# A two-layer graph attention kernel: attention vector in PSUM, two slots for tile sums, and part of the first loop's VectorE work on GpSimd

### Which function is being tuned?

```python
def gatv2(x, src, dst, Ws, bs, Wd, bd, attn):
    H, D = attn.shape
    fs = (x @ Ws + bs).reshape(-1, H, D)
    fd = (x @ Wd + bd).reshape(-1, H, D)
    e = jax.nn.leaky_relu(fs[src] + fd[dst], 0.2)
    logits = jnp.einsum('ehd,hd->eh', e, attn)
    m = jax.ops.segment_max(logits, dst, num_segments=N)
    ex = jnp.exp(logits - m[dst])
    denom = jax.ops.segment_sum(ex, dst, num_segments=N)
    alpha = ex / denom[dst]
    out = jax.ops.segment_sum(alpha[:, :, None] * fs[src], dst, num_segments=N)
    return jax.nn.elu(out)

h = jnp.maximum(_layernorm(x), 0.0)
g = gatv2(h, src, dst, W1s, b1s, W1d, b1d, attn1)
h = layer_norm(g + h, ln1_w, ln1_b)
out = layer_norm(gatv2(h, src, dst, Wos, bos, Wod, bod, attno), lno_w, lno_b)
return x + out
```

### What was edited?

In the first loop the attention vector is copied once into PSUM (column 2048 on) and read from there; the second loop's products read it there too. The tile sums take turns in two PSUM slots in place of three. GpSimd adds the eight side columns of edges 2 and 3 into the columns that VectorE then reduces together with the products (rows of 97 columns a head), and GpSimd subtracts the maximum. VectorE's first addition of the next tile stands before the maximum of this one. TensorE's fold of the next tile stands ahead of the first edge of this one. Source gathers are issued one after each edge's sum, in place of two after every second one. Some scratch areas in PSUM move to other banks (left out below).

```diff
@@ -271,6 +270,9 @@
         idx_ready = sem("idx_ready")
         rows_in_a = [[sem(f"rows_in_a{l}_{r}") for r in range(RING)] for l in range(2)]
         rows_in_b = [[sem(f"rows_in_b{l}_{r}") for r in range(RING)] for l in range(2)]
+        side_ready = sem("side_ready")
+        a_up = sem("a_up")
+        quad_max = sem("quad_max")
         dlt_ready = [sem(f"dlt_ready{l}") for l in range(2)]
         exp_done = [sem(f"exp_done{l}") for l in range(2)]
         prod3_ready = sem("prod3_ready")
...
@@ -303,7 +305,7 @@
         y_stored = sem("y_stored")
         heads = (H1, 1)
-        PER = (6, 4)
+        PER = (3, 4)
         FOLD = 6
         ORDER = ((0, 1, 3, 2), (0, 1, 2, 3))
         ROWS = [((0, P),)] * (NC - 1) + [((0, NLAST - 1), (NLAST - 1, NLAST))]
...
@@ -345,6 +347,13 @@
             return fflat[:, c * D:(c + 1) * D] if c < RING else zflat[:, (c - RING) * D:(c - RING + 1) * D]
+
+        A_PS = 2048
+        z97 = z[:, 2:G, :].rearrange("p j (h n) -> p j h n", h=H1)
+
+        def heads_of(ap, H):
+
+            return ap.rearrange("p (h d) -> p h d", h=H)
         def gmx(l):
...
@@ -492,11 +501,11 @@
             for t in range(QT):
                 po.indirect_dma_start(srcq[:, t, :], None, src_win,
                                       bass.IndirectOffsetOnAxis(ap=e0i[:, t:t + 1], axis=0)).then_inc(srcq_in, 16)
-            def sources(l, t, u, half):
-                for j in (2 * half, 2 * half + 1):
-                    po.indirect_dma_start(gring[:, u, j, :], None, fs_table[l],
-                                          bass.IndirectOffsetOnAxis(ap=srcq[:, t, j:j + 1], axis=0))\
-                        .then_inc((rows_in_a, rows_in_b)[half][l][u], 16)
+            def source(l, t, u, j):
+
+                po.indirect_dma_start(gring[:, u, j, :], None, fs_table[l],
+                                      bass.IndirectOffsetOnAxis(ap=srcq[:, t, j:j + 1], axis=0))\
+                    .then_inc((rows_in_a, rows_in_b)[j // 2][l][u], 16)
             def destinations(l, t, u):
                 po.indirect_dma_start(fring[:, u, :], None, fd_table[l],
...
@@ -509,14 +518,29 @@
                     po.wait_ge(tbl_stored[k], stored_count(l, k, NC))
                 po.wait_ge(idx_ready, 1)
                 for t in range(2):
-                    sources(l, t, t, 0)
-                    sources(l, t, t, 1)
+                    for j in range(G):
+                        source(l, t, t, j)
                 for k in range(4):
                     po.wait_ge(tbl_stored[k], stored_count(l, k, 2 * NC))
                 for t in range(RING):
                     destinations(l, t, t)
-                sources(l, 2, 2, 0)
-                sources(l, 2, 2, 1)
+                for j in range(G):
+                    source(l, 2, 2, j)
+
+            def side_columns(t):
+
+                u = t % RING
+                po.wait_ge(rows_in_a[0][u], (t // RING + 1) * 48)
+                po.wait_ge(rows_in_b[0][u], (t // RING + 1) * 32)
+                nc.gpsimd.tensor_tensor(z97[:, :, :, D // H1], gring[:, u, 2:G, D:ROW], bc(fring[:, u, D:ROW], 1, 2),
+                                        ALU.add).then_inc(side_ready, 1)
+
+            def shifted(t):
+
+                u = t % RING
+                po.wait_ge(quad_max, t + 1)
+                nc.gpsimd.tensor_tensor(dlt[:, u, :, :], lgt[:, :, :], bc(gmax[:, t, :], 1, G), ALU.subtract)\
+                    .then_inc(dlt_ready[0], 1)
             def weigh3(t):
...
@@ -528,19 +552,27 @@
             for l in range(2):
                 first_gathers(l)
-                for t in range(RING, QT):
+                if l == 0:
+                    side_columns(0)
+                for t in range(QT):
                     u = t % RING
-                    po.wait_ge(dlt_ready[l], t - (RING - 1))
-                    destinations(l, t, u)
+                    more = t + RING < QT
                     if l == 0:
-                        weigh3(t - RING)
-                    po.wait_ge(sum_mm[l], (t - RING) * G + 2)
-                    sources(l, t, u, 0)
-                    po.wait_ge(sum_mm[l], (t - RING) * G + 4)
-                    sources(l, t, u, 1)
-                if l == 0:
-                    for t in range(QT - RING, QT):
+                        shifted(t)
+                    if more:
+                        if l == 0:
+                            po.wait_ge(side_ready, t + 1)
+                        else:
+                            po.wait_ge(dlt_ready[1], t + 1)
+                        destinations(l, t + RING, u)
+                    if l == 0:
                         weigh3(t)
+                        if t + 1 < QT:
+                            side_columns(t + 1)
+                    if more:
+                        for at, j in enumerate(ORDER[l]):
+                            po.wait_ge(sum_mm[l], t * G + at + 1)
+                            source(l, t + RING, u, j)
                 cb = combine_views(heads[l])
...
@@ -595,7 +627,7 @@
             def save(l, t, u):
                 act.wait_ge(sum_mm[l], (t + 1) * G)
-                b = 2 * u
+                b = 2 * (u % 2)
                 row = vres[:, ds(t, 1), :].rearrange("p a n -> p (a n)")
                 nc.scalar.activation(row[:, 0:HALF], ps[:, b, 0:HALF], ACT.Copy)
                 nc.scalar.activation(row[:, HALF:ROW], ps[:, b + 1, 0:HALF], ACT.Copy).then_inc(sum_saved[l], 1)
...
@@ -621,17 +653,17 @@
                 for k in range(4):
                     act.wait_ge(tbl_stored[k], stored_count(l, k, 2 * NC))
                 weigh(l, 0, 0)
-                for t in range(1, RING):
-                    weigh(l, t, t)
+                for t in range(1, SIX):
+                    weigh(l, t, t % RING)
                     save(l, t - 1, t - 1)
-                with act.Fori(1, LOOPS) as i:
-                    for u in range(RING):
-                        weigh(l, i * RING + u, u)
-                        save(l, i * RING + (u - 1), (u - 1) % RING)
-                for t in range(LOOPS * RING, QT):
+                with act.Fori(1, QT // SIX) as i:
+                    for k in range(SIX):
+                        weigh(l, i * SIX + k, k % RING)
+                        save(l, i * SIX + (k - 1), (k - 1) % SIX)
+                for t in range(QT // SIX * SIX, QT):
                     weigh(l, t, t % RING)
-                    save(l, t - 1, (t - 1) % RING)
-                save(l, QT - 1, (QT - 1) % RING)
+                    save(l, t - 1, (t - 1) % SIX)
+                save(l, QT - 1, (QT - 1) % SIX)
                 cb = combine_views(heads[l])
                 act.wait_ge(w_arg, l + 1)
...
@@ -879,7 +911,7 @@
             step(nc.vector.tensor_copy(items[0:1, 0:ITEMS, 1], chunkof[0:1, :]))
             step(tt(items[0:1, 0:ITEMS, 0], iota_lo[0:1, 0:ITEMS], chunkof[0:1, :], ALU.subtract))
             pick(rel, dstq[:, :], float(P))
-            nc.vector.memset(redu[:, :, :], 0.0).then_inc(prep_done, 1)
+            nc.vector.memset(neglog[:, :, :], 0.0).then_inc(prep_done, 1)
             def pad_slots():
...
@@ -888,88 +920,81 @@
                 step(tt(srcf, srcf, mask[:, :, :], ALU.mult))
                 tt(srcq[:, :, :], srcq[:, :, :], srcf, ALU.add).then_inc(idx_ready, 1)
-            def logits(l, t, u, trip, first=False):
-
-                H = heads[l]
-                per = PER[l]
-                base = t * per
-                k = [0]
-
-                def mark(ins):
-                    k[0] += 1
-                    ins.then_inc(loop_step[l], 1)
-                    return k[0]
-
-                def need(count):
-                    ve.wait_ge(loop_step[l], base + count)
-
-                def pair(half, wide):
+            def first_pair(t, u, trip):
+
+                ve.wait_ge(rows_in_a[0][u], (trip + 1) * 48)
+                tt(z[:, 0:2, :], gring[:, u, 0:2, :], bc(fring[:, u, :], 1, 2), ALU.add).then_inc(loop_step[0], 1)
+
+            def logits_by_head(t, u, trip, first=False, last=False):
+
+                base = t * PER[0] + 1
+                ve.wait_ge(loop_step[0], base)
+                two = z[:, 0:2, 0:D]
+                nc.vector.scalar_tensor_tensor(two, two, 0.0, bc(psf[:, A_PS:A_PS + D], 1, 2), ALU.max, ALU.mult)\
+                    .then_inc(z_ready, 1)
+                ve.wait_ge(rows_in_b[0][u], (trip + 1) * 32)
+                two = z97[:, :, :, 0:D // H1]
+                tt(two, gring[:, u, 2:G, 0:D].rearrange("p j (h d) -> p j h d", h=H1),
+                   bc(heads_of(fring[:, u, 0:D], H1), 1, 2), ALU.add).then_inc(loop_step[0], 1)
+                ve.wait_ge(loop_step[0], base + 1)
+                nc.vector.scalar_tensor_tensor(two, two, 0.0, bc(heads_of(psf[:, A_PS:A_PS + D], H1), 1, 2),
+                                               ALU.max, ALU.mult).then_inc(loop_step[0], 1)
+                ve.wait_ge(loop_step[0], base + 2)
+                ve.wait_ge(side_ready, t + 1)
+                if not first:
```

(174 more changed lines are left out.)

### Where does the old version spend its time?

How to read it: one execution, slowest core, us unless ns; L and a number is a source line. 1 busy time by engine, 2 the same in 40 slices (tenths; PEclk the granted TensorE clock), 3 DMA queues, 4 the chain that set the end, 5 groups by cost and what they waited for, 6 DMA issues and landing times.

```text
span 1233.2 us, 15005 instructions
## 1 busy us (share of the span) xinstructions
PE 1023.2 (83%) x4289; PEld 667.7 (54%) x4290; DVE 997.8 (81%) x1505; ACT 561.2 (46%) x1525; POOL 674.8 (55%) x552
## 2 busy tenths in 40 slices
PE   6996688888888888886994998599998998998970
PEld 4553556666555555553884554244444444446860
DVE  6753899999999999998886844699999999993238
ACT  2000477777777777775004000266555556660012
POOL 1276488888888888881000020377777777740014
PEclk9998699999999999998997999699999999998995
DMA  7224377777667767751005032388888888860001
GB/s 265 104 58 157 111 206 197 196 200 197 196 191 195 201 197 196 200 183 77 1 0 198 33 104 103 129 261 266 264 266 261 260 267 265 265 195 34 0 26 63
DMA packets 46661, 203.05 MB, mean 165 GB/s; under 512 B 9190, under 2 KB 9816, under 8 KB 46376
## 3 DMA queue, kind: packets, MB, share of 16 engines
q0 software_dynamic: 35776, 170.96, 46.6%
q1 hardware_dynamic: 10856, 31.73, 7.0%
HBM read 190.43 MB, written 12.23 MB: 164 GB/s over the span
## 4 chain that ended last, share of the span: by engine, by line
PE 42%; DVE 29%; issue 18%; ACT 6%; DMA 2%; POOL 1%; DVEq 1%; ACTq 0%; SPq 0%; POOLq 0%
PE ps L1194 13%; DVE z L909 13%; PE ps L1326 11%; PE ps L1285 10%; DVE z L957 7%; PE ps L1295 5%; ACT gring L593 3%; DVE lgt L927 1%; DVE lgt L931 1%; ACT dlt L589 1%; PE ps L1329 1%; POOL gring L497 1%; DMA gring<-fs_table,srcq 1%; DVE gmax L934 1%; DMA fring<-fd_table,dstrow 1%
## 5 line engine op out<-in xcount | busy, mean ns | idle before, releaser
L497 POOL DMA_INDIRECT gring<-fs_table,srcq x344 | 431.8, 1255 | 302.2 <-DMA fs_table<-vres 163.0
L1285 PE MATMUL ps<-gring,ident 128*128 128x388 f32 x1376 | 499.7, 502 | 87.7 <-POOL gring L525 36.8
L1285 PEld LDWEIGHTS ps<-gring,ident 128*128 128x128 f32 x1376 | 249.2, 191 | 297.9 <-POOL gring L525 61.7
L585 ACT ACTIVATE gring<-gring 128x96 f32<-128x96 f32 x1032 | 278.8, 360 | 1.4
L909 DVE TENSOR_TENSOR z<-gring,ps 128x1540 f32<-128x1540 f32 x86 | 151.1, 1756 | 29.4 <-PE ps L1295 29.4
L909 DVE TENSOR_TENSOR z<-gring,fring 128x1552 f32<-128x1552 f32 x86 | 153.5, 1785 | 17.0 <-DMA fring<-fd_table,dstrow 11.7
L962 DVE SCALAR_TENSOR_TENSOR z<-z,a 128x770 f32<-128x770 f32 x172 | 158.5, 959 | 1.5
L957 DVE SCALAR_TENSOR_TENSOR z<-z,a 128x1536 f32<-128x1536 f32 x86 | 152.3, 1771 | 2.9
L1326 PE MATMUL ps<-vres,gring 128*128 x564 | 146.7, 401 | 4.0 <-DVE gring L1061 3.5
L502 POOL DMA_INDIRECT fring<-fd_table,dstrow x86 | 110.3, 1282 | 71.2 <-DMA fd_table<-vres 29.0
L593 ACT ACTIVATE gring<-gring,dlt 128x776 f32<-128x776 f32 x172 | 147.9, 930 | 1.4
(11 more groups left out here) (215 smaller groups left out, 832.5 us busy)
## 6 DMA issues: line engine op xcount, KB each, us to landing
gring<-fs_table,srcq POOLq DMA_INDIRECT x344, 4.7
fs_table<-vres SPq DMA_DIRECT2D x10, 388.0 KB, 2.4
fd_table<-vres SPq DMA_DIRECT2D x10, 388.0 KB, 2.5
gring<-in_L_gnn_W1s_dram SPq DMA_DIRECT2D x1, 2304.0 KB, 10.2
vres<-in_L_gnn_W1d_dram SPq DMA_DIRECT2D x1, 2304.0 KB, 18.2
gring<-in_L_gnn_Wos_dram SPq DMA_DIRECT2D x1, 2304.0 KB, 11.9
vres<-in_L_gnn_Wod_dram SPq DMA_DIRECT2D x1, 2304.0 KB, 17.3
h_saved<-vres SPq DMA_DIRECT2D x1, 1920.0 KB, 8.9
```

The lines of the kernel that those rows point to most:

```text
L497: po.indirect_dma_start(gring[:, u, j, :], None, fs_table[l], bass.IndirectOffsetOnAxis(ap=srcq[:, t, j:j + 1], axis=0))\
L585: last = nc.scalar.activation(part, part, ACT.Copy, scale=gring[:, u, j, D + h:D + h + 1])
L1285: last = mm(ps[:, 2 * u + hf, 0:HALF], ident[:, :], gring[:, u, j, hf * HALF:(hf + 1) * HALF], start=(at == 0), stop=(at == G - 1), skip_g ...
```

### How fast was the old version?

| what | value |
|---|---|
| time, median of three runs | 1236.3 us |
| the profiled execution's own time / its span | 1234.92 us / 1233.2 us |
| VectorE (DVE) busy, whole span | 81% |
| TensorE matmuls (PE) busy, whole span | 83% |
| first loop, 400 to 500 us: DVE / PE / GpSimd (POOL) / ScalarE (ACT) busy | 95.55 / 88.73 / 86.33 / 74.16 us |
| the same stretch: instructions of DVE (9 to a tile) | 90 |
| granted TensorE clock there | 1.00 |

### Faster or slower?

Run time went up by 4.4%.

The changed kernel took 1290.87 us (median; 1284.33 to 1295.55, 4 runs) against 1236.56 us: a ratio of 1.0437, 95% interval 1.0388 to 1.0486. The profiled execution took 1295.55 us, with a span of 1293.5 us, which is 60.3 us more than before.

What follows compares the result with a forecast made beforehand. The prediction took a ring of waits through GpSimd's subtraction to bound the first loop at 10.5 us a tile against 10.0: 0.5 x 42 = 21 us more, nothing for the second loop, so 1257 us, range 1230 to 1270.

Steps and rivals of the forecast that it cites:

- the direction: Whole kernel: slower, 1257 us, with chance 0.75 for slower, 0.07 for same and 0.18 for faster.
- the ring: First loop: waits from one GpSimd subtraction through ScalarE, TensorE and last gather to the next, 10.4 to 10.5 us a tile.
- the size: First loop: 10.5 us a tile against 10.0 before, 0.5 x 42 = 21 us more in all.
- The last gather takes 0.95 us, being unblocked: First loop, last step before the next subtraction: GpSimd's source gather counted at its unblocked time, 0.95 us.
- held gathers: First loop: some gathers held back as one of 1.61 us was, so 10.5 us taken from 10.4 to 10.5.
- VectorE alone would allow 9.4 to 9.5 us: First loop: with side-column addition (0.39 us) and subtraction (0.19 us) off VectorE, its work alone sets 9.4 to 9.5 us a tile.
- its other side: First loop: ring closes faster than its parts say, VectorE sets the tile, time near 1214 us; chance of faster 0.18.
- The second loop gains and loses nothing: Second loop: keeps its instructions and its limit, two PSUM slots suffice, so nothing was counted.

### Why the prediction had the direction and the ring, but under half of the size

The main cause is that GpSimd was given two duties on which ScalarE and VectorE wait, the subtraction of the maximum and the addition of the side columns, and that both stand in its program behind gathers that wait for TensorE's sum of an earlier tile. So each closes a ring: a chain of waits that leads from one tile's work through the other engines to the same work of a later tile, and whose length sets the pace. Four kernels that differ only in who does these two duties, the rest of the change in all of them, show it:

| subtraction of the maximum | side columns | time, us | a tile of the first loop, us |
|---|---|---|---|
| GpSimd | GpSimd (the change) | 1290.9 | 11.17, and 12 times 12.42 |
| VectorE | GpSimd | 1283.4 | 10.0 to 10.8 and 12.5 to 12.8 by turns |
| GpSimd | VectorE | 1284.6 | 11.32 |
| VectorE | VectorE | 1215.4 | 9.44, 9.44, 9.93 |

The kernel before took 1236.6 us. Either duty alone costs 68 to 69 us against having both on VectorE, and the two together 75 us: each closes a ring of its own over the waiting engines, and with one gone the other binds. The rest of the change (the vector in PSUM, the earlier addition, the fold put first, two slots) gains 21 us.

Of the 75 us, 44 come with a gather of GpSimd that is held by an addition of VectorE. With both duties left on GpSimd and one input of VectorE's second addition taken from PSUM in place of SBUF (which leaves out the destination rows of edges 2 and 3, so that kernel serves for timing alone) the time was 1247.0 us. The other 32 us are what the rings cost without this hold.

Point by point:

- *The subtraction closes a ring over subtraction, exponential, products, three edges, and last gather, and this is longer than the tile before.* Right. The trace of the changed kernel shows the ring to the end: 4.97 us from the subtraction until TensorE starts on the second product, 4.18 for three edges, 0.27 to the gather, 1.74 for the gather and 0.02 to the next subtraction, 11.18 in all. The first three of these the prediction had within 0.15 us each (4.9, 4.3 and 0.27).
- *The last gather takes 0.95 us, being unblocked.* This is the step that failed. The gather took 1.74 us in the tiles of 11.17 us, because VectorE's second addition, both of whose inputs lie in SBUF, ran beside it. In the kernel with one of these inputs in PSUM the gather took 0.94 us and the tile 10.38 us, which is what the predicted terms give. The prediction had allowed up to 0.1 us a tile for held gathers, as if the hold came by chance. But a ring repeats with the same phases: in 27 of the 39 tiles between the first and the last two the same gather met the same addition, and in the other twelve the gather ahead of it did. The price of 0.95 us was read from one gather of the second loop. In the first loop of the kernel before, the trace had a mean of 1.44 us (300 to 500 us):

```profile
L497 POOL DMA_INDIRECT gring<-fs_table,srcq x80 | 115.3, 1442 | 22.1 <-issue 22.1
```

- *TensorE's clock.* The prediction gave it no term and no reason for that. The mean granted clock in the first loop was 0.95, where it had been 0.99, and twelve tiles took 12.42 in place of 11.17 us. Ten of the twelve had a granted clock of 0.86; the other two had 1.00, so the clock is not the whole cause. What all twelve share is the hold: the third gather was late, met the second addition and took 1.62 to 1.87 us in place of 0.94, and the last gather still had to follow, 0.30 + 0.95 = 1.25 us more. With the side columns on VectorE and the subtraction on GpSimd twelve tiles had a granted clock of 0.85 and took 11.3 to 11.5 us, hardly more than the 11.32 of the others.
- *The size.* The 39 tile distances that are left when the first and the last two are taken off took 394.8 us before and 450.6 us after. Of these 55.8 us, 10 are the ring without the hold (39 x 0.26, from 10.38 against 10.12 a tile, the mean before), 31 the held last gather (39 x 0.79) and 15 the tiles in which the third gather was held (12 x 1.25). The prediction had 21 us, all for the ring, with 10.5 against 10.0 us a tile: that term was about twice too large, which hid a part of what the hold was missing.
- *VectorE alone would allow 9.4 to 9.5 us.* Not shown, and probably too long. Without the two duties VectorE was busy 9.0 us a tile (376.4 us in the 42 tile distances of the changed kernel's first loop), and no kernel ran at that limit. The kernel with both duties on VectorE took 9.6 us a tile on the mean and 1215.4 us in all. That this is close to the 1214 us that the prediction gave for its other side is luck: there the ring was to close faster with the duties on GpSimd, while here it was opened.
- *The second loop gains and loses nothing.* Nearly right: 318.7 us before, 316.6 after. The attention vector in PSUM is not what made the difference: with the vector back in SBUF it was 316.5.
- The prediction did not name the second ring, through the side columns. It changed little of the time, as the table shows, but it spoils a repair that moves only the subtraction back (1283.4 us). Putting the next tile's subtraction ahead of the last gather, still on GpSimd, is no repair either: the kernel took 1283.3 us, for then the subtraction itself was held (1.48 in place of 0.26 us) and a gather too (2.13 in place of 0.94).

What stays open: why the granted clock fell in some tiles and not in others. In the changed kernel TensorE had been idle 1.7 and 0.55 us of each tile while it waited for products, but it had been so in tiles that no fall followed as well. Why the third gather was late in the two long tiles at a granted clock of 1.00 is open too; the kernel with one input in PSUM has longer tiles (11.7 us) at the same two places. The 9 us that the changed kernel lost outside the loops in its profiled execution were not looked into, and the fold's new place, the two slots and the earlier addition were not tried one by one.

### What carries over to other kernels?

Before an operation is given to another engine because it is small there, read what stands ahead of it in that engine's program and what each of those waits for: an operation of 0.26 us cost 69 us because a gather that waits for the last tile's sum stood before it. Follow the waits once round, and if they come back to the start, the sum of that ring is the tile's time, however idle the engines are. In such a ring take the longest duration that the neighbours' work can give a step and not its shortest, and look for further rings before one is repaired.

### What did the runs show of the hardware?

- A gather issued by GpSimd takes 0.94 us and is held while VectorE runs an instruction with both tensor inputs in SBUF: issued at 419.61 us beside an addition that ran until 420.52 it took 1.74 us, and ended 0.83 us after it. Beside VectorE's products with the attention vector in PSUM gathers took 0.94 us; with the vector in SBUF the products hold them too, and the changed kernel took 1340.0 in place of 1290.9 us. The Trainium skill, page "SBUF — State Buffer", section "SBUF: two separate sides", says that VectorE and GpSimd share a pair of SBUF ports under an exclusive lock, which a VectorE instruction with two SBUF inputs holds for its whole length against a GpSimd operation that reads SBUF. The trace agrees for the subtraction, which reads SBUF (1.48 us held, 0.26 us free), and for the gathers, which take their row numbers from SBUF; whether it is this reading that is held, no run here shows.
- The hold works the other way as well. With the side columns on VectorE, VectorE's first addition, 1.76 us in the changed kernel, took 2.14 us when it started at 407.62 while GpSimd's product of edge 3 ran until 408.12.
- TensorE's clock did not follow its busy share alone. With the next subtraction ahead of the last gather TensorE was busy 80% of 400 to 500 us and kept a granted clock of 1.00; the changed kernel was busy 80% too and got 0.97, and with only the subtraction back on VectorE it was busy 85% and got 0.91.
